# A quantised feed-forward unrolled and staggered: chunks of one batch beside tiles of the last, its weights rounded in the stage before

**Profiler page.** How to read it: one execution, slowest core, us unless ns; L and a number is a source line. 1 busy time by engine, 2 the same in 40 slices (tenths; PEclk the granted TensorE clock), 3 DMA queues, 4 the chain that set the end, 5 groups by cost and what they waited for, 6 DMA issues and landing times.

```text
span 2769.6 us, 35429 instructions
## 1 busy us (share of the span) xinstructions
PE 2305.3 (83%) x13930; PEld 1859.4 (67%) x13930; DVE 1381.4 (50%) x2229; ACT 1241.9 (45%) x1858; POOL 515.3 (19%) x353
## 2 busy tenths in 40 slices
PE   6994999959333489989999999999796699957995
PEld 4774999837122257678999999898574344337885
DVE  3655666465654445543333333333454454446665
ACT  3432777624144343334444544444442254424663
POOL 1002788500011200000000000000001200007882
PEclk9996999979655689989999999999898698968998
DMA  3004566500200000000000000100000000025564
GB/s 108 1 1 137 205 225 223 171 29 1 95 0 0 0 1 1 0 31 31 16 16 31 31 16 17 55 1 1 1 1 10 1 2 2 4 69 175 200 208 146
DMA packets 52071, 156.58 MB, mean 57 GB/s; under 512 B 13506, under 2 KB 30671, under 8 KB 40016
## 3 DMA queue, kind: packets, MB, share of 16 engines
q0 software_dynamic: 22080, 104.98, 11.2%
q1 hardware_dynamic: 29840, 49.48, 5.3%
HBM read 139.45 MB, written 18.38 MB: 57 GB/s over the span
## 4 chain that ended last, share of the span: by engine, by line
PE 78%; DVE 11%; issue 4%; POOL 3%; ACT 2%; DMA 2%; SPq 1%; DVEq 0%; POOLq 0%; ACTq 0%
PE PS L458 13%; PE PS L436 13%; PE PS L811 10%; PE PS L828 7%; PE PS L1298 4%; PE PS L1273 4%; PE PS L2255 2%; PE PS L1590 2%; PE PS L1610 2%; PE PS L2268 1%; POOL b_qb L1839 1%; PE PS L1285 1%; PE PS L1247 1%; PE PS L2234 1%; PE PS L1578 1%
## 5 line engine op out<-in xcount | busy, mean ns | idle before, releaser
L584 DVE TENSOR_TENSOR L2f_hl<-L2f_h,L2f_hh 128x512 fp32r<-128x512 f32 x256 | 176.8, 691 | 463.5 <-ACT L2f_hh L510 463.5
L507 ACT ACTIVATE L2f_h<-PS,cols 128x512 f32<-128x512 f32 x256 | 175.9, 687 | 373.4 <-PE PS L436 373.4
L458 PE MATMUL PS<-L2f_w2h,L2f_hl 128*128 128x256 f32 x1024 | 290.2, 283 | 0.0
L458 PE MATMUL PS<-L2f_w2l,L2f_hh 128*128 128x256 f32 x1024 | 290.0, 283 | 0.0
L458 PE MATMUL PS<-L2f_w2h,L2f_hh 128*128 128x256 f32 x1024 | 288.5, 282 | 0.0
L436 PE MATMUL PS<-xh,L2f_w1h 128*128 128x512 f32 x512 | 206.1, 403 | 1.7 <-DVE xl L558 1.7
L436 PE MATMUL PS<-xl,L2f_w1h 128*128 128x512 f32 x512 | 203.7, 398 | 0.0
L458 PEld LDWEIGHTS PS<-L2f_w2h,L2f_hh 128*128 128x128 f32 x1024 | 195.4, 191 | 11.8
L458 PEld LDWEIGHTS PS<-L2f_w2l,L2f_hh 128*128 128x128 f32 x1024 | 195.2, 191 | 11.8
L436 PE MATMUL PS<-xh,L2f_w1l 128*128 128x512 f32 x512 | 203.0, 397 | 0.0
L458 PEld LDWEIGHTS PS<-L2f_w2h,L2f_hl 128*128 128x128 f32 x1024 | 196.6, 192 | 0.0
(11 more groups left out here) (501 smaller groups left out, 5938.3 us busy)
## 6 DMA issues: line engine op xcount, KB each, us to landing
Wff<-in_L_w SPq DMA_DIRECT2D x18, 1024.0 KB, 4.8
Wraw<-in_L_wkv SPq DMA_DIRECT2D x2, 2048.0 KB, 9.1
L0f_z<-L0f_back SPq DMA_DIRECT2D x8, 512.0 KB, 7.4
L3f_z<-L3f_back SPq DMA_DIRECT2D x8, 512.0 KB, 7.4
X<-in_x SPq DMA_DIRECT2D x1, 2048.0 KB, 9.0
Wraw<-in_L_wq SPq DMA_DIRECT2D x2, 1024.0 KB, 11.2
Wraw<-in_L_wo SPq DMA_DIRECT2D x2, 1024.0 KB, 13.2
L0f_rows<-L0f_XN SPq DMA_DIRECT2D x4, 512.0 KB, 5.1
```

What stands on the lines that cost most here:

```text
L458: mm = pe.matmul(out, st.hT[hi][:, n % 4, i * P:(i + 1) * P], st.w2[e % 2][wi][:, fc, :], start=(fc == 0 and i % 2 == 0 and k == 0), stop= ...
L507: act.activation(st.h32[:, n % 4, :], PS[:, n % 4, :], ACT.Gelu, bias=bias)
L584: dve.tensor_tensor(st.hT[1][:, n % 4, :], st.h32[:, n % 4, :], st.hT[0][:, n % 4, :].bitcast(F32), ALU.subtract)\
```

**Timings so far.**

| | us |
|---|---|
| median of 3 runs | 2772.63 (2771.72 to 2772.96) |
| the profiled execution, its span | 2769.6 |
| the stage, from the first DVE row of it to the last | 697.94 to 984.45 |
| weights: sums and rounding | 699.12 to 712.34 |
| norm of the 4 batches, to the first chunk matmul | 712.75 to 756.44 |
| 4 batches, chunks and tiles | 756.44 to 984.45 |
| of the first batch: its last chunk ends on DVE at | 777.64 |
| in 735 to 975: chunk groups on DVE, L2039, L2045, L2046, mean ns | 691, 744, 752 (x32) |
| in 735 to 975: peak reduction on DVE, L2060, mean ns | 1219 (x16) |
| in 800 to 900: busy PE, DVE, ACT, POOL | 39.65, 50.09, 42.16, 15.45 |
| granted TensorE clock in 800 to 900 | 0.60 |

**Computes.**

```python
def act_quant(x):
    scale = 127.0 / jnp.clip(jnp.max(jnp.abs(x), axis=-1, keepdims=True), 1e-05)
    return jnp.clip(jnp.round(x * scale), -128, 127) / scale
def weight_quant(w):
    scale = 1.0 / jnp.clip(jnp.mean(jnp.abs(w)), 1e-05)
    return jnp.clip(jnp.round(w * scale), -1, 1) / scale
def bit_linear(x, w):
    return jnp.einsum('bsd,hd->bsh', act_quant(x), weight_quant(w))   # forward value
...
x = x + _L0_ffn_ref(_layernorm(x, axis=-1), ...)      # 8 experts, 2 picked per row
x = x + _L1_xattn_ref(_layernorm(x, axis=-1), ...)
# the stage of the change, w1 1024x256, w2 256x1024:
h = bit_linear(_layernorm(x), w1)
h = depthwise_conv1d(h.transpose(0, 2, 1), conv_w, conv_b).transpose(0, 2, 1)   # 3 taps along the 512 rows
x = x + bit_linear(jax.nn.silu(h), w2)
x = x + _L2_xattn_ref(_layernorm(x, axis=-1), ...)
```

**Patch.** The weights are rounded in `bit_weights_vector`, which VectorE runs behind the last expert group and ahead of adding the rows that come back; the rounded weights stay in SBUF until the stage. Inside the stage the hardware loops are gone. The program runs B + 1 = 5 phases of 8 slots. A slot of phase s holds one chunk of batch s and half of one tile of batch s - 1, and slots 0 to 4 hold one part each of the norm of batch s + 1. Tile outputs go to the banks of SC, so that chunk matmuls own MM; `ys` and `xn` have two buffers. The rounded values stay float32 with the rounding constant still added: GpSimd's pass over `qb` and DVE's second pass over `xn` are gone, and ScalarE takes the constant off while it moves the turned values out of PSUM. TP has one turned tile over both banks where it had two bfloat16 tiles of one bank each.

The diff, cut to its core; only added lines are shown, the lines that they replace stand in the kernel above:

```diff
+        def pick_vector_end(dve, st):
...
+        BIT_AT = SHARED + 17 * 4096
...
+            st.sig = Once(ctx, nc, name, norm_signals.stage(dict(
...
+            st.wt = Arena(nc, wt_at)("b_wt", [P, 2048], F32)
+            kept = Arena(nc, BIT_AT)
+            st.w1i = kept("b_w1i", [P, DC, HID], BF16)
+            st.w2i = kept("b_w2i", [P, HC, D], BF16)
...
+            low = Arena(nc, XH_AT)
+            st.ys = [low(f"b_ys{v}", [P, HC, S], F32) for v in range(2)]
...
+            st.xn = [ar(f"b_xn{v}", [P, BT, D], F32) for v in range(2)]
...
+        def bit_weights_tensor(pe, st):
...
+            pe.matmul(PS[:, 6, 0:2], onesF[:, :], st.asum, start=True, stop=True).then_inc(sg("wsum_full"), 1)
+        def bit_weights_vector(dve, st, free):
...
+            dve.wait_ge(*free)
...
+            go(dve.tensor_scalar(st.wm, PS[:, 6, 0:2], 1.0 / (HID * D), 1e-5, ALU.mult, ALU.max))
+            go(dve.reciprocal(st.winv, st.wm))
...
+        def bit_tensor(pe, st):
...
+            tp_free = [None]
+            def take():
+                if tp_free[0] is not None:
+                    pe.wait_ge(*tp_free[0])
...
+            def up(n):
+                b, fc = divmod(n, HC)
+                if n >= 2:
+                    pe.wait_ge(*sg.at("h_scaled", n - 1))
+                if fc == 0:
+                    pe.wait_ge(*sg.at("xi_made", b + 1))
+                for c in range(DC):
+                    mm = pe.matmul(MM[:, n % 2, :], st.w1i[:, c, fc * P:(fc + 1) * P], st.xiT[:, c, b * S:(b + 1) * S], start=(c == 0), stop=(c == DC - 1))
+                mm.then_inc(sg("h_full"), 1)
+            def turn(m):
+                b, i = divmod(m, BT)
+                pe.wait_ge(*sg.at("y_ready", HC * (b + 1)))
+                if m >= 2:
...
+                    mm = pe.transpose(SC[:, m % 2, fc * P:(fc + 1) * P], st.ys[b % 2][:, fc, i * P:(i + 1) * P], const("ident"))
+                mm.then_inc(sg("y_turned"), 1)
+            def back(m):
+                take()
+                pe.wait_ge(*sg.at("q32_ready", m + 1))
+                for fc in range(HC):
+                    mm = pe.transpose(TP[:, fc // 4, (fc % 4) * P:(fc % 4 + 1) * P], st.q32[:, m % 2, fc * P:(fc + 1) * P], const("ident"))
+                mm.then_inc(sg("q_turned"), 1)
+                tp_free[0] = sg.at("yT_ready", m + 1)
+            def down(m):
+                pe.wait_ge(*sg.at("yT_ready", m + 1))
+                for fc in range(HC):
+                    mm = pe.matmul(SC[:, m % 2, 0:D], st.yT[:, m % 2, fc, :], st.w2i[:, fc, :], start=(fc == 0), stop=(fc == HC - 1))
+                mm.then_inc(sg("o_full"), 1)
+            scale(0)
+            rows(0)
+            up(0)
+            for s in range(B + 1):
+                for j in range(HC):
+                    n = HC * s + j
+                    m = BT * (s - 1) + j // 2
+                    if s < B and j + 1 < HC:
+                        up(n + 1)
+                    if j % 2 == 0 and 1 <= m <= T:
+                        down(m - 1)
+                    if s:
+                        if j % 2 == 0:
+                            turn(m)
+                        else:
+                            back(m)
+                    if s + 1 < B:
+                        if j == 4:
+                            scale(s + 1)
+                        if j == 6:
+                            rows(s + 1)
+                if s + 1 < B:
+                    up(HC * (s + 1))
+            down(T - 1)
...
+                act.activation(st.xiT[:, :, b * S:(b + 1) * S], TP, ACT.Identity, bias=nmagic[:, 0:1]).then_inc(sg("xi_made"), 1)
...
+            def middle(n):
+                act.wait_ge(*sg.at("h_scaled", n + 1))
+                if n >= 2:
+                    act.wait_ge(*sg.at("y_ready", n - 1))
...
+                act.activation(st.t1[:, n % 2, :], st.hpad[:, n % 2, 2:S + 2], ACT.Identity, scale=col("conv_w", fc * 3 + 1), bias=col("conv_b", fc))\
+                    .then_inc(sg("t1_ready"), 1)
+            def silu(n):
+                b, fc = divmod(n, HC)
+                act.wait_ge(*sg.at("conv_done", n + 1))
+                if b >= 2 and fc == 0:
+                    act.wait_ge(*sg.at("y_turned", BT * (b - 1)))
...
+            def quant(m):
+                s = m % 2
+                act.wait_ge(*sg.at("inv_ready", m + 1))
+                if m >= 2:
+                    act.wait_ge(*sg.at("q_turned", m - 1))
+                act.activation(st.q32[:, s, :], SC[:, s, :], ACT.Identity, scale=st.inv2[:, s:s + 1], bias=magic[:, 0:1])\
+                    .then_inc(sg("q32_ready"), 1)
+            def move(m):
+                act.wait_ge(*sg.at("q_turned", m + 1))
...
+                act.activation(st.yT[:, m % 2, :, :].rearrange("p f q -> p (f q)"), TP.rearrange("p a q -> p (a q)"), ACT.Identity, bias=nmagic[:, 0:1])\
+                    .then_inc(sg("yT_ready"), 1)
+            scale(0)
+            rows(0)
+            middle(0)
+            for s in range(B + 1):
+                for j in range(HC):
+                    n = HC * s + j
+                    m = BT * (s - 1) + j // 2
+                    if s < B:
+                        if n + 1 < HC * (s + 1):
+                            middle(n + 1)
+                        silu(n)
+                    if s:
+                        if j % 2 == 0:
+                            quant(m)
+                        else:
+                            move(m)
+                    if s + 1 < B:
+                        if j == 4:
+                            scale(s + 1)
+                        if j == 6:
+                            rows(s + 1)
+                if s + 1 < B:
+                    middle(HC * (s + 1))
+        def bit_vector(dve, st):
...
+            def norm(b, part):
...
+                    if b >= 2:
+                        dve.wait_ge(*sg.at("ln_turned", b - 1))
+                    for i in range(BT):
...
+                        dve.tensor_scalar(xn[:, i, :], X[:, t, :], mv[:, t, 0:1], rstd[:, 0, t:t + 1], ALU.subtract, ALU.mult)\
...
+                    dve.wait_ge(*sg.at("norm_steps", 9 * b + 4))
...
+                if part == 3:
+                    if b:
+                        dve.wait_ge(*sg.at("sbc_full", b))
...
+                if part == 4:
+                    for i in range(BT):
+                        dve.tensor_scalar(xn[:, i, :], xn[:, i, :], st.inv[:, i:i + 1], MAGIC, ALU.mult, ALU.add).then_inc(sg("xn_ready"), 1)
+            def scaled(n):
+                b, fc = divmod(n, HC)
...
+                if fc == 0:
...
+                    dve.wait_ge(*sg.at("t1_ready", n - 1))
+                    dve.wait_ge(*sg.at("conv_done", n - 1))
+                dve.tensor_tensor(st.hpad[:, n % 2, 2:S + 2], MM[:, n % 2, :], st.sbc[:, b * S:(b + 1) * S], ALU.mult).then_inc(sg("h_scaled"), 1)
+            def conv(n):
...
+                dve.wait_ge(*sg.at("t1_ready", n + 1))
+                dve.wait_ge(*sg.at("h_scaled", n + 1))
...
+            def peak(m):
...
+                dve.wait_ge(*sg.at("y_turned", m + 1))
+                go(dve.tensor_reduce(st.m2[:, s:s + 1], SC[:, s, :], AX.X, ALU.max, apply_absolute_value=True))
...
+                go(dve.tensor_scalar(st.dq2[:, s:s + 1], st.m2[:, s:s + 1], st.wm[:, 1:2], 1.0 / 127.0, ALU.mult, ALU.mult))
...
+            def add(m):
...
+                dve.scalar_tensor_tensor(X[:, m, :], SC[:, s, 0:D], st.dq2[:, s:s + 1], X[:, m, :], ALU.mult, ALU.add).then_inc(sg("x_done"), 1)
+            for part in range(5):
+                norm(0, part)
+            for s in range(2):
+                dve.memset(st.hpad[:, s, :], 0.0).then_inc(sg("pads"), 1)
+            dve.wait_ge(*sg.at("pads", 2))
+            scaled(0)
+            for s in range(B + 1):
+                for j in range(HC):
+                    n = HC * s + j
+                    m = BT * (s - 1) + j // 2
+                    if s < B:
+                        if n + 1 < HC * (s + 1):
+                            scaled(n + 1)
+                        conv(n)
+                    if s and j % 2 == 0:
+                        peak(m)
+                    if j % 2 and m >= 1:
+                        add(m - 1)
+                    if s + 1 < B:
+                        if j < 5:
+                            norm(s + 1, j)
+                if s + 1 < B:
+                    scaled(HC * (s + 1))
+            add(T - 1)
...
+            if run(3):
+                bit_weights_vector(dve, f1, m0.sig.at("g2_done", NG * m0.nu))
+            if run(1):
+                pick_vector_end(dve, m0)
...
+            if run(3):
+                bit_weights_tensor(pe, f1)
```

More of the change, by code:

```diff
@@ L168, in program @@
         magic = keep("magic", [P, 1], F32)
+        nmagic = keep("nmagic", [P, 1], F32)
         onesR = keep("onesR", [2, P], F32R)
@@ L1047, in pick_vector @@
                     weights(g + 1, 1)
+        def pick_vector_end(dve, st):
+            sg = st.sig
             if st.src is not X:
```

(215 more changed lines are left out.)

82 lines of the change are left out of this document (removed).

**After the run.** Run time went down by 3.2%.

| | before | after |
|---|---|---|
| median, us (4 runs each, same chip) | 2772.37 | 2681.26 |
| lowest to highest | 2771.72 to 2772.96 | 2680.45 to 2688.17 |
| profiled span | 2769.6 | 2678.6 |
| the stage in the profile | 697.44 to 984.45 = 287.0 | 698.93 to 893.26 = 194.3 |

The ratio is 0.9677 (95% interval 0.966 to 0.9694): 91 us faster, at the fast end of the forecast's range of 2680 to 2727 us, 1.3 us from its edge. The stage gives 92.7 us; it begins 1.5 us later than before.

A forecast was written before the change was run, and what follows sets the result against it. Latency, not an engine, was taken to bound the 287 us stage. Opening 17, phases 27, 132 and 42, end 3 make 221, about 216 with higher clock; saving 71, less 1 given back, gives 2703 us, range 2680 to 2727.

The forecast's parts named there:

- the ring: Phases 1 to 3: peak, rounding, back, move, down and turn wait in a closed loop, about 11 us per tile.
- What bounds the stage before: Stage of 287 us before the change: latency bounds it; VectorE, the busiest engine, works for half the time in 800 to 900 us.
- The weights fit into the wait on the way back: 13.2 us of weights move into VectorE's 15.99 us wait for returning rows, behind the last expert matmul; 1 us charged.
- Opening: Start of the new stage: one batch's norm, scale, turning and first matmul, about 17 us; then phase 0, 27 us.
- Phases 1 to 3: Chunks beside tiles: VectorE alone would need 36 us; the closed loop makes 44 us per phase, 132 for three.
- The 5 us that I allowed for the higher clock: Whole new stage: some of it run at the higher TensorE clock, lowering the sum from 221 to about 216 us.
- Phase 4 and the end: End of the new stage: tiles alone, in series, 42 us; last product and add 3 us.
- The way in which it could end slower: Chunk and tile in a slot never overlap, rounding's 13 us fully delay the rows' addition: stage 287, time 2786 us.

**Why the prediction had the direction and the ring right in the main, and the saving too small.**

The change saved 91.1 us (2772.37 to 2681.26); 70 were forecast. The main cause of the gain is the stagger, chunks of one batch beside tiles of the last: in the changed kernel with the stagger alone taken out the time was 2755.26 us, and the stage 269.8 us instead of 194.3. A chunk string of 26.6 us and a tile string of 38.8 us, run in turn there, fit together into a phase of 38 us. Rounding the weights a stage earlier is worth 12.7 us of the stage and about 9 of the time; spreading three norms over the slots is worth 6.8 us of the stage (201.1 us with all norms ahead). These three come to 95 us, and the stage gave 92.7, so all the rest of the change together brings nothing net beside them.

One part of that rest is large all the same. With GpSimd's pass put back into the staggered kernel the time was 2732.19 us, 47 us more, so about half of the gain needs the pass to be gone. The terms depend on each other and can't be added up: the new order of the tile's steps costs about what the dropped pass saves, as said below.

Step by step:

- **What bounds the stage before: latency, no engine.** Right. VectorE was the busiest, at half the time, and the stage is now a third shorter. VectorE isn't far from a bound in places now: it is busy for 91% of phase 0 and 85% of phase 2, and one turn of phase 2 is its rows alone.
- **The weights fit into the wait on the way back, 1 us given back.** They fit, and nothing is given back. With the rounding put back into the stage the returned rows were added 16.68 us behind the last expert row, with it in the gap 16.71, and the second pair of batches 1.4 us later; but the stage began 159.7 and 159.4 us behind that row. It began 1.5 us later than in the kernel before, where the last expert row had come 1.8 us earlier.
- **Opening (norm of the first batch, its first matmul) 17 us, phase 0 27 us.** 14.7 and 25.3: 4 us too long together.
- **Phases 1 to 3: a closed ring through the Silu ahead of the move, 11 us per tile, not VectorE's work.** The path of the ring is right for seven of the twelve turns, a turn being the time from one tile's peak to the next: their chain of waits is peak, norm part where there is one, taps, Silu, move, product, turning. Four turns go by rounding and turning back, and one is VectorE's rows alone. A GpSimd pass of 2.77 us in the ring's other branch, between rounding and turning back, cost 1.2 to 5.6 us per tile, 3.0 on average.

  The size of the ring is the term that was mis-sized most: 114.6 us for the three phases, not 132. Two things made it so.

  The first is TensorE's clock. Product and turning were taken at 1.9 us each, from a row of 1.92 us at a granted clock of 0.50. In the changed kernel the clock was 0.76, 0.91 and 0.73 in the three phases, and the product's row was 1.05 us in six of the twelve turns. From the product's start to the next peak the four turns of a phase took 9.9, 8.3 and 12.0 us together, where four times 3.8 make 15.2. By this estimate the clock is worth 5.3, 6.9 and 3.2 us in the three phases. The misses were 4.8, 6.2 and 7.7 us (39.2, 37.8 and 36.3 us from peak to peak, where 44 were forecast), so the clock covers phases 1 and 2. The 5 us that I allowed for the higher clock in the whole stage were far too few.

  The second is phase 3. It has no norm parts, yet it was priced like the others; some 4.5 us of its miss are left beside the clock, and one of its turns takes 9.4 us even at a granted clock of 0.54.
- **Phase 4 and the end: 42 + 3 us.** 39.8. The clock was 0.63 and the rows have the lengths that I took. The six steps of a turn sum to 9.75 of its 9.97 us, so the handovers are nearly all inside the rows, and 10.5 per tile was too much; the last product and addition lie inside the 39.8.
- **The way in which it could end slower: no overlap, 2786 us.** It did not happen. Even without the stagger the kernel stayed at 2755.26 us.

What the dropped pass saves, the new order of the tile's steps takes back. Before, with the pass, a tile took 9.6 us, because the next tile was turned while this one was rounded. In the new order the product of a tile stands ahead of the next one's turning in TensorE's queue: with the pass in it a tile alone takes 12.7 us, and without it 10.0. The old order without the pass was not tried, with or without the stagger.

The change also leaves out seven of the eight table loads that ScalarE had in the stage, two of 1.28 us per batch. The Trainium skill, page "ScalarE: Activation LUTs", section "What ACT_TABLE_LOAD costs", gives about 1283 ns for one; the trace of before has that mean. The section adds a drain of about 1380 ns to each switch; in that trace the next row starts 0.01 us behind the load (815.83 with 1.28 us, then 817.12), so no drain is seen behind it, and the second load of the batch starts 0.02 us behind the row ahead of it (817.12 with 1.52 us, then 818.66). The kernel without the stagger lacks the loads too, so they lie within the 21 us that are not the stagger's.

**What to carry to other kernels.**

When no engine is full, write down the ring that a software pipeline will form, through every engine's queue and in queue order, and price it from row starts; then ask which row of an unrelated task stands in a queue on that ring. Two strings of work of 26.6 and 38.8 us that leave different engines idle took 37.6 to 39.1 us here when they were interleaved slot by slot, about as long as the longer one, and the higher clock has a part in that. Price TensorE's rows at both levels of the clock, as bounds, and don't carry the level of the old schedule over. Price a phase that lacks one of the tasks by itself. And when a pass is put into a ring, ask first how long the branch that it stands in had been waiting: 2.9 us became 1.15 in one turn.

**What the runs showed of the hardware.**

The staggered schedule had a faster TensorE. With tiles alone, in the kernel without the stagger, the granted clock was 0.50, the lower level of 1.2 GHz throughout, in the first two batches, and 0.59 in the third; staggered it was 0.76, 0.91 and 0.73. Yet tiles alone had 0.66 to 0.68 in the first three turns of phase 4 of the changed kernel, and one turn of its phase 3, with chunks beside it, had 0.54. So the stagger isn't all that decides it. Stretches of the changed kernel from peak to peak, two of them at 0.67 and 0.54 and one at 1.00, the level of 2.4 GHz:

```profile
742.00:752.90 10.90, 6.03 (x27) 4.24 (x28) 8.88 (x24) 5.72 (x7) 1.26 (x2) 0.67 0.00 0
...
781.20:790.60 9.40, 3.77 (x29) 2.79 (x28) 9.16 (x24) 5.07 (x6) 1.26 (x2) 1.00 0.00 0
...
836.10:845.50 9.40, 6.63 (x29) 4.13 (x26) 6.42 (x13) 5.10 (x6) 0.00 (x0) 0.54 0.00 0
```

Ahead of the rise came phase 1, in which chunk matmuls fall between the tile's steps. The Trainium skill, page "TensorE: Matmul & The Clock Gate", section "What's actually happening", says that the throttled clock is the default and activity releases it; the traces of the staggered phases agree in direction. How much of the stagger's 68 us is the clock and how much the overlap was not tried apart. An estimate from rows: with tiles in turn a product and the turning behind it took 3.63 us (768.27 to 771.90), twelve times 43.6; in phases 1 to 3 of the changed kernel twelve of them took 30.2, so some 13 us at most are the clock's there.
